# Attention weights applied in groups of heads, with filler matmuls, folded scan states and router scores held in PSUM

**Trace summary.** One profiled execution on the slowest core, in us unless ns is written; L12 is line 12 of the kernel. 1 busy time (PEld: TensorE's weight loads), 2 busy tenths in 40 slices (PEclk: granted clock), 3 DMA queues, 4 the chain that ended last, 5 costly groups with the idle time before them and its releaser, 6 DMA issues.

```text
span 241.4 us, 3529 instructions; the slowest of 8 cores (238.5 to 241.4 us)
## 1 busy us (share of the span) xinstructions
PE 192.8 (80%) x1266; PEld 130.3 (54%) x1266; DVE 178.7 (74%) x311; ACT 160.1 (66%) x249; POOL 130.0 (54%) x163
## 2 busy tenths in 40 slices
PE   6979687778754999979996556699867889889993
PEld 6847433345422459857864212543365648776871
DVE  4578899999999947894788873775563479686660
ACT  6279979995645325754653889998379984655451
POOL 4593999889975625997593306400001016553461
PEclk9997979999997699999999555999979999999998
DMA  5719993600000570007000000000000017002900
GB/s 117 197 14 190 291 310 88 271 0 0 3 0 3 108 240 0 3 3 230 35 0 3 0 1 0 1 3 0 0 0 3 1 33 233 0 3 41 241 6 22
DMA packets 7075, 16.24 MB, mean 67 GB/s; under 512 B 1185, under 2 KB 3090, under 8 KB 7058
## 3 DMA queue, kind: packets, MB, share of 16 engines
q1 hardware_dynamic: 7058, 16.02, 24.2%
HBM read 15.66 MB, written 0.36 MB: 66 GB/s over the span
## 4 chain that ended last, share of the span: by engine, by line
PE 35%; DVE 28%; ACT 13%; issue 9%; DMA 8%; POOL 4%; POOLq 1%; SPq 0%; DVEq 0%; ACTq 0%
PE pair L830 10%; DVE m_h L577 8%; PE pair L1207 5%; DMA m_b_sb<-b_rows 4%; PE bank L845 4%; PE bank L416 4%; ACT a_d L1189 3%; ACT a_d L1194 3%; DVE m_hc L584 3%; DMA e_c<-mix 3%; PE bank L1161 2%; PE bank L347 2%; DVE e_cu L931 2%; DVE a_d L1169 2%; ACT a_d L1185 2%
## 5 line engine op out<-in xcount | busy, mean ns | idle before, releaser
L905 POOL TENSOR_TENSOR e_h_lo<-e_h,e_h_hi 128x512 f16<-128x512 f32 (+1 forms) x36 | 40.0, 1114 | 44.9 <-ACT e_h_hi L885 44.9
L338 POOL TENSOR_TENSOR m_h<-m_b_sb,m_dx 128x512 f32<-128x512 f32 x30 | 39.7, 1350 | 7.2 <-DMA m_b_sb<-b_rows 3.8
L830 PE MATMUL pair<-e_x_hi,ew_gate_up_hi 128*128 128x256 f16 x136 | 37.2, 273 | 1.6 <-DVE e_h L917 0.8
L830 PE MATMUL pair<-e_x_hi,ew_gate_up_lo 128*128 128x256 f16 x136 | 37.1, 273 | 0.0
L830 PE MATMUL pair<-e_x_lo,ew_gate_up_hi 128*128 128x256 f16 x136 | 37.1, 273 | 0.0
L416 PE MATMUL bank<-m_hc,const_ident 128*128 128x512 f32 x64 | 33.3, 649 | 0.0
L577 DVE TENSOR_TENSOR_SCAN m_h<-pair,m_h 128x1024 f32<-128x1024 f32 x14 | 31.9, 2281 | 0.9 <-POOL m_h L338 0.9
L492 ACT ACTIVATE pair<-m_delta,mw_small 128x255 f32<-128x255 f32 x56 | 23.2, 461 | 7.9 <-DVE m_h L577 7.9
L879 ACT ACTIVATE pair<-pair 128x512 f32<-128x512 f32 x23 | 13.4, 581 | 16.9 <-PE pair L830 16.8
L885 ACT ACTIVATE e_h_hi<-e_h 128x512 f16<-128x512 f32 (+1 forms) x36 | 21.6, 600 | 3.2 <-DVE e_h L934 2.7
L1169 DVE TENSOR_SCALAR a_d<-bank 128x512 f32<-128x512 f32 x24 | 16.1, 687 | 10.0 <-PE bank L1161 8.2
(11 more groups left out here) (244 smaller groups left out, 425.8 us busy)
## 6 DMA issues: line engine op xcount, KB each, us to landing
e_c<-mix SPq DMA_DIRECT2D x13, 512.0 KB, 7.4
m_b_sb<-b_rows SPq DMA_DIRECT2D x7, 512.0 KB, 7.3
ew_raw_gate_up<-w_gate_up SPq DMA_DIRECT2D x4, 512.0 KB, 9.9
ew_raw_down<-w_down SPq DMA_DIRECT2D x2, 384.0 KB, 14.0
ew_raw_down<-w_down SPq DMA_DIRECT2D x1, 320.0 KB, 14.2
own_x<-x SPq DMA_DIRECT2D x2, 128.0 KB, 3.2
mw_in_w<-w_in_w SPq DMA_DIRECT2D x1, 256.0 KB, 3.6
m_b_sb<-b_rows SPq DMA_DIRECT2D x1, 256.0 KB, 6.5
```

The costliest lines, as they stand in the source:

```text
L338: ins = self.nc.gpsimd.tensor_tensor(self.h[:, pair % 4, :, c], self.b_sb[:, 2 * m:2 * m + 2], self.dx[:, b, c:c + 1].to_broadcast([P, 2, ...
L830: ins = self.nc.tensor.matmul(bank[:, k * T:(k + 1) * T], w[:, e, side], x[:, b], start=(i == 0), stop=(i == 2))
L905: self.nc.gpsimd.tensor_tensor(self.h_lo[:, k, own], self.h[:, k, own], self.h_hi[:, k, own], ALU.subtract).then_inc(self.s["h_lo_ready"], 1)
```

**Timings so far.**

- time, median of 3 runs: 243.62 us (242.97 to 244.04)
- the profiled execution: time, span of its slowest core: 243.15 us, 241.4 us
- spans of the 8 cores: 238.5 to 241.4 us
- mean granted TensorE clock, dies 0 and 1: 0.929, 0.924
- busy: TensorE, VectorE, ScalarE, GpSimd: 80%, 74%, 66%, 54%
- chain that ended last: TensorE, VectorE, ScalarE: 35%, 28%, 13%

**Reference program.**

```python
x = x + mamba(layernorm(x))             # scan over 256 tokens, 16 states of 256 channels
x = x + ffn(layernorm(x))               # 16 experts (top 8 by sigmoid scores + bias) and a shared one
x = x + shepard_attention(layernorm(x)) # 16 heads of 8 channels
x = x + ffn(layernorm(x))               # the same weights again

# shepard_attention, per head
sq = q2 + k2.T - 2 * Q @ K.T
W = (1e-4 + sqrt(max(sq, 0))) ** -2
out = (W / (1e-4 + W.sum(-1))) @ V      # then gated by G and projected
```

**Change tried.**

- The first batch's weighted sums of heads 4 to 15 no longer stand one by one behind the second batch's scores 1 to 12; they stand in three groups of four heads behind scores 5, 9 and 13. The second batch's scores rotate through four banks, not three.
- Filler matmuls are added: 6 and 8 around the first batch's query and key transposes, 2 behind each of its scores 0 to 12, 20 ahead of the second batch's transposes and 4 behind them, 20 in place of 12 ahead of its query and key transposes, 8 ahead of the first transposed router shares.
- The products of the last two pairs of states are added up by GpSimd (two halves into one), and TensorE adds one half each, behind the second and third up projections. The second batch's output projection and routing move one step later in the expert steps.
- Router scores and chosen scores lie in PSUM, and the first batch's choice is one block, ahead of a multiplication.
- In the first batch's attention ScalarE makes the upper halves of queries and keys, and VectorE sums the squares ahead of the lower halves. Some work of GpSimd stands elsewhere in its queue.

The diff, cut to its core:

```diff
+    def fold_states(self, g, pair):
+
+        g.eng.wait_ge(self.s["hc_ready"], pair + 1)
+        n0, n1 = (self.hc[:, pair % 2, n] for n in range(2))
+        self.nc.gpsimd.tensor_tensor(n0, n0, n1, ALU.add).then_inc(self.s["folded"], 1)
+
+    def add_folded(self, t, pair):
+
+        t.eng.wait_ge(self.s["folded"], t.next(self.s["folded"]))
+        last = pair % PAIRS == PAIRS - 1
+        ins = self.nc.tensor.matmul(self.y_ps[:], self.k.ident[:], self.hc[:, pair % 2, 0].rearrange("p c t -> p (c t)"), start=False, stop=last)
+        if last:
             ins.then_inc(self.s["y_ready"], 1)
 
     def project_out(self, t, b):
...
         self.stats, self.mv, self.nrm = sb("stats", [P, TT, 6]), sb("mv", [P, TT, 2]), sb("nrm", [P, 4, TT])
         self.xn = sb("xn", [P, TT, DM])
         self.x_hi, self.x_lo = sb("x_hi", [P, NB, T], FP16), sb("x_lo", [P, NB, T], FP16)
-        self.th, self.score, self.sel, self.left, self.chosen, self.comb = (
-            sb(n, [P, TT, 3 * NE if n == "comb" else NE]) for n in ("th", "score", "sel", "left", "chosen", "comb"))
+        self.sel, self.left, self.comb = (sb(n, [P, TT, 3 * NE if n == "comb" else NE]) for n in ("sel", "left", "comb"))
...
         a.eng.wait_ge(self.s["gates_ready"], a.next(self.s["gates_ready"]))
-        self.nc.scalar.activation(self.th[:].rearrange("p a e -> p (a e)"), self.t_ps[:, 0:TT * NE], ACT.Exp if by_exp else ACT.Tanh,
+        self.nc.scalar.activation(self.t_ps[:, TT * NE:2 * TT * NE], self.t_ps[:, 0:TT * NE], ACT.Exp if by_exp else ACT.Tanh,
                                   scale=-1.0 / W_SCALE if by_exp else 0.5 / W_SCALE).then_inc(self.s["th_ready"], 1)
 
...
             self.nc.vector.tensor_copy(self.qk[:, :, side, :, 0:DH], self.by_head(b, side)).then_inc(self.s["hi_ready"], 1)
 
+    def upper_on_scalar(self, a, b):
+        a.eng.wait_ge(self.s["qkvg_ready"], b + 1)
+        for side in range(2):
+            self.nc.scalar.activation(self.qk[:, :, side, :, 0:DH], self.by_head(b, side), ACT.Copy).then_inc(self.s["hi_ready"], 1)
+
...
 
+    def sum_squares(self, v, b):
+        v.eng.wait_ge(self.s["sq_ready"], v.next(self.s["sq_ready"]))
+        v.link(self.nc.vector.tensor_reduce(self.norms[:, 0], self.square[:].rearrange("p a (h d) -> p a h d", d=DH), AX.X, ALU.add))
+
     def squared_norms(self, v, b):
 
         nc, qk, norms = self.nc, self.qk, self.norms
-        v.eng.wait_ge(self.s["sq_ready"], v.next(self.s["sq_ready"]))
-        v.link(nc.vector.tensor_reduce(norms[:, 0], self.square[:].rearrange("p a (h d) -> p a h d", d=DH), AX.X, ALU.add))
         v.link(nc.vector.tensor_scalar(norms[:, 1], norms[:, 0], -0.5, None, ALU.mult))
         for side, at in ((0, 24), (1, 26)):
             ins = nc.vector.tensor_copy(qk[:, :, side, :, at], norms[:, 1, :, side * NH:(side + 1) * NH])
...
             mw = MambaWeights(nc, early, ctx)
             mamba = Mamba(nc, early, ctx, x_sb, mw, k, (pair0, pair1, *bank[4:8]), b_rows)
 
-        attention = Attention(nc, ctx, ctx, x_sb, aw, k, score_banks=((bank[5], bank[7], bank[2], bank[0]), (bank[5], bank[7], bank[4])), front_banks=((bank[5], bank[7]), (bank[2], bank[3])),
+        attention = Attention(nc, ctx, ctx, x_sb, aw, k, score_banks=((bank[5], bank[7], bank[2], bank[0]), (bank[5], bank[7], bank[4], bank[2])), front_banks=((bank[5], bank[7]), (bank[2], bank[3])),
                               av_banks=(bank[0:2], (bank[5], bank[7])), tail_banks=((bank[2], bank[3]), (bank[5], bank[7])))
         x_tiles, out_tiles = (a.rearrange("b (n p) d -> p (b n) d", p=P) for a in (x, out))
         FIRST, SECOND = 0, 1
...
+                    experts.make_pick(g)
                 if b == SECOND and m in (6, 7):
                     for half in range(2):
                         ew.lower_on_pool(g, m, half)
-            for half in range(2):
-                ew.lower_on_pool(g, 4, half)
+            ew.lower_on_pool(g, 4, 0)
+            for pair in (NB * PAIRS - 2, NB * PAIRS - 1):
+                mamba.fold_states(g, pair)
             for j in range(NB):
                 for s in range(STEPS):
+                    if j == 0 and s == 2:
+                        experts.norm_for_scalar(g)
                     experts.lower_h(g, j, s)
                     if j == 0 and s == 0:
...
                 if b == SECOND and m == 2:
                     t.eng.wait_ge(mamba.s["rows_ready"], NB)
                     experts.transpose_x(t)
-                if b == SECOND and m == 4:
+                if b == SECOND and m == 3:
+                    mamba.stay_busy(t, 8, mamba.t2)
                     experts.transpose_comb(t)
                 if pair < NB * PAIRS - 2:
...
                     mamba.stay_busy(t, 2, mamba.t2)
             t.eng.wait_ge(mamba.s["scanned"], NB * PAIRS)
             for s in range(STEPS):
-                experts.tensor_step(t, 0, s)
+                experts.up(t, 0, s)
                 if s == 1:
-                    mamba.add_states(t, NB * PAIRS - 2)
-                    mamba.add_states(t, NB * PAIRS - 1)
+                    mamba.add_folded(t, NB * PAIRS - 2)
                 if s == 2:
+                    mamba.add_folded(t, NB * PAIRS - 1)
+                if s == 5:
+                    experts.transpose_x(t)
+                if s == 6:
+                    experts.route(t, 1)
+                if s == 8:
+                    experts.transpose_comb(t)
+                experts.down_late(t, 0, s)
+                if s == 3:
                     t.eng.wait_ge(mamba.s["gate_ready"], NB)
                     mamba.project_out(t, SECOND)
-                if s == 4:
-                    experts.transpose_x(t)
-                if s == 5:
-                    experts.route(t, 1)
-                if s == 7:
-                    experts.transpose_comb(t)
             for s in range(STEPS):
                 if experts.picked(1, s):
                     experts.pick_c(t, 1, s)
...
                     attention.project(t, FIRST)
                 experts.down_late(t, 1, s)
             experts.down(t, 1, STEPS - 3)
+            mamba.stay_busy(t, 6, experts.t_ps)
             attention.transpose_qk(t, FIRST)
+            mamba.stay_busy(t, 8, experts.t_ps)
             for h in range(NH):
                 attention.score(t, FIRST, h)
-                if h == 4:
+                if h < 13:
+                    mamba.stay_busy(t, 2, experts.t_ps)
+                if h == 7:
                     experts.down(t, 1, STEPS - 2)
-                if h == 9:
+                if h == 10:
                     experts.down(t, 1, STEPS - 1)
-                if h == 11:
+                if h == 13:
                     experts.transpose_y(t, 1)
+            mamba.stay_busy(t, 20, bank[1])
             attention.transpose_z(t, SECOND)
+            mamba.stay_busy(t, 4, bank[1])
             attention.project(t, SECOND)
-            mamba.stay_busy(t, 12, bank[1])
+            mamba.stay_busy(t, 20, bank[1])
             attention.transpose_qk(t, SECOND)
             attention.weigh(t, FIRST, 0)
             for h in range(NH):
                 attention.score(t, SECOND, h)
-                if 1 <= h <= 12:
-                    attention.weigh_head(t, FIRST, h + 3)
+                if h in (5, 9, 13):
+                    attention.weigh(t, FIRST, (h - 1) // 4)
             attention.transpose_av(t, FIRST)
             mamba.stay_busy(t, 8, experts.y_ps)
...
                     experts.squash(a, by_exp=True)
                     ew.upper_and_scale_on_scalar(a, 6)
+                if b == SECOND and m == 4:
+                    experts.read_c(a, 0)
                 if b == SECOND and m == 5:
-                    experts.read_c(a, 0)
...
             mamba.silu_gate(a, SECOND)
             for j in range(NB):
                 for s in range(STEPS):
-                    if j == 0:
-                        if s == 3:
-                            mamba.update(a, SECOND)
-                        if s == 4:
-                            experts.normalise_on_scalar(a, 1)
-                        if s == 5:
-                            experts.upper_x(a, 1)
-                        if s == 6:
-                            experts.squash(a, by_exp=False)
-                        if s == 8:
-                            experts.upper_c(a, 1)
-                            experts.read_c(a, 1)
+                    if j == 0 and s == 6:
+                        experts.upper_x(a, 1)
                     if j == 1 and s == 7:
                         attention.squares_on_scalar(a, FIRST)
+                        attention.upper_on_scalar(a, FIRST)
                     experts.silu(a, j, s)
+                    if j == 0 and s == 3:
+                        mamba.update(a, SECOND)
...
                     v.eng.wait_ge(ew.bias_loaded, 16)
-                    experts.choose(v, 0, by_exp=True)
-                if b == SECOND and m == 5:
-                    experts.choose(v, 2)
```

(76 more changed lines are left out.)

2 lines of the change are left out of this document (1 added, 1 removed).

**Forecast.** The prediction took ScalarE to bound the attention, idle in three waits for VectorE's distances. From 243.6 us it took 5.75 us for the waits and 1 us for folds and earlier router shares: 236.9 us, range 233.5 to 240.8 us.

**After the run.** Change in run time: -4.1%.

The changed kernel takes 233.70 us (median of 4 runs, 233.16 to 234.01) where the kernel before takes 243.67 us on the same chip: a ratio of 0.9592 (95% interval 0.9562 to 0.9622), 10.0 us less. The profiled execution's slowest core has a span of 231.4 us, for 241.4 us before. One execution of a later run (260.32 us, with single heads) and one of the kernel before (257.36 us), in which one die showed a lower clock, are left out of the ratios.

A forecast was written before the change was run, and what follows sets the result against it.

The forecast's parts named there:

- The grouped sums: First batch's weighted sums in attention: three groups of four heads remove ScalarE's three waits before the second batch's roots, 5.75 us.
- The front: Up to the second batch's first silu: GpSimd's two folds and the earlier router shares together were credited with 1 us.
- The fillers: Filler matmuls on TensorE, 84 of them in attention at 0.24 us each: counted as nothing in the sum.
- the 14 fillers around the query and key transposes: First batch's attention: 0.24 us each, some 3 us, of which about 2 us stand in the way of the first score.
- faster scores: First batch's scores, where the clock is 0.50: they can give ScalarE back at most some 2 us.
- The way to a slower end: Attention's 84 fillers take twice 20 us if the clock stays at 0.50; kernel ends near 247 us; chance of slower 0.06.

**Why the prediction was right in its time and wrong in two of its terms.**

The time, 233.7 us, lies near the lower end of the range given (233.5 to 240.8 us) and 3.2 us under the predicted 236.9 us. One term was right, and two large ones were missed in opposite directions: 6.4 us more were gained ahead of the second batch's experts than counted, and 4.2 us were lost in the first batch's attention where nothing was counted. That the time still fell into the range is in part luck, as the one hides much of the other; without the fillers of the first batch's attention, which had no price in the sum, the kernel took 227.16 us, below the range.

**Main cause of the measured outcome.** Two things made the kernel faster: the weighted sums in groups of four heads (undone alone, the kernel took 240.62 us for 233.70 us, 6.9 us more), and the shorter choice of experts with its scores in PSUM (undone alone, 236.99 us, 3.3 us more). Against them stand the fillers in the first batch's scores: taken out alone, the kernel took 227.16 us, 6.5 us less.

**The grouped sums, predicted at 5.75 us: right.** The step was that the first batch's weighted sums, one head at a time, 1.05 us each in TensorE's queue, hold up the second batch's scores, and with them ScalarE; that four heads together take as long as one; and that ScalarE's waits of 0.57, 3.29 and 1.89 us ahead of the second batch's roots go, with nothing behind them to swallow the gain. After the change the four roots run in one piece of 7.31 us, and the way from the second batch's first root to the last layer's first silu is 24.90 us for 30.99 us before. With single heads put back alone, and the fourth score bank kept, the waits came back at 1.30, 3.29 and 1.88 us. Only the size of a group was missed: at a granted clock of 0.51 two of the three took 1.95 us and not 1.09 us, which cost ScalarE no wait. That heads in different columns run together is what the Trainium skill states in "TensorEngine Tiling (Array Packing)", section "Key Properties": different tiles can execute weight loads and matmuls in parallel. The trace of the kernel before agrees: 16 passes of four heads in 1.09 us, 4 passes of one head in 1.05 us.

**The front (all up to the second batch's first silu in the first expert layer), credited with 1 us for the folds and the earlier router shares together: mis-sized; 7.4 us were gained there.** The sum has no term for the router scores in PSUM and gives no reason for that. The rows were in the trace of the kernel before: operations of the first batch's choice on 32 elements that took 0.70 to 1.15 us, each ending together with a GpSimd operation. In PSUM they take 0.17 to 0.20 us. With the scores put back into SBUF alone, the second batch's first silu came 2.9 us later (103.27 us for 100.37 us) and the kernel took 3.3 us more. Another 2.1 us lie in TensorE's clock: before, TensorE waited 3.00 us for the shares, its clock fell, the last added states took 3.57 us for 1.88 us, and the first silu came 5.02 us behind the start of the last scan, for 2.88 us after. This part belongs to no single change: with the scores in PSUM, but the choice in its old order and without its 8 fillers, TensorE waits at most 1.81 us and the clock stays at 1.00; with the scores in SBUF, but the new order and the fillers, it waits 1.45 us for the shares and the clock stays at 1.00 as well. The earlier router shares, for which part of the credit was given, give nothing beside the scores in PSUM: in the old order the kernel took 232.96 us. The folds gave 1.1 us at their place and 0.6 us at the end, within the credit. The rest of the 7.4 us, some 1.3 us, was not taken apart, and is no more than the cores of one execution differ by there.

**The fillers, counted as nothing: wrong; those of the first batch's scores cost 6.5 us.** The price of the 14 fillers around the query and key transposes was seen and about right: they take 3.3 us (predicted 3 us), and the first distance comes 1.9 us later behind the squares with the fillers than without them (predicted about 2 us). The step that failed is the other side of the sum, that faster scores give some 2 us back to ScalarE, together with the 26 fillers between the scores, which were given no delay of their own at the full clock. They give nothing back: two fillers behind each head take 0.64 us of TensorE's queue, a head then starts every 0.96 us, and VectorE (0.69 us a head) and ScalarE wait for scores. With all 40 taken out, at a mean clock of 0.63, ScalarE waits 0.20 us at most between its roots, the first root comes 3.5 us sooner behind the squares and the last another 3.0 us sooner. The full clock was bought with a TensorE that is 100% busy, and that busy share says nothing of use. Against the kernel before, the loss in this stage is only 4.2 us (25.0 us from the squares to the last root for 20.8 us), since without the fillers the stage is 2.3 us shorter than before, 18.6 us. What of the change does that (casts moved to ScalarE, later down projections, a later update) was not taken apart.

**The way to a slower end** that was named, fillers that take 20 us of the queue at a clock that stays low, did not come about: the clock did rise, to 1.00 from 122 to 156 us. The harm came with the clock at 1.00.

**Not settled.** The 44 fillers around the second batch's transposes in attention were not tried alone. Of the 1.1 us gained in the last expert layer, 0.75 us lie between the second batch's first silu and its shares, where a choice falls (3.31 us for 4.06 us); the rest was not traced.

**What to carry to other kernels.**

Before a filler goes into an engine's queue, read who waits in that stage: where another engine sets the pace at the low clock too, fillers can be nothing but a delay, and a clock at 1.00 with TensorE 100% busy can be the slower kernel (233.70 us here, for 227.16 us without 40 of the fillers). Look for small VectorE operations that take several times what their size asks, and compare their ends with GpSimd's; moving one operand to PSUM took one of them from 0.70 to 0.19 us. Matmuls that use a quarter of the columns belong side by side in the queue (four heads in 1.09 us, one in 1.05 us), and grouped so that the work which another engine waits for comes first.

**What was not expected of the hardware.**

A TensorE at a mean clock of 0.63 through 14 us left ScalarE, which set the pace, with waits of 0.20 us at most, and the fillers that held it at full rate cost 6.5 us. With the sums grouped, TensorE had less work there, and its clock was about half from 160.5 to 174 us, where it had been at 1.00; ScalarE's four roots beside it ran without a wait. In the kernel before, waits ran through three engines: VectorE waited for GpSimd (3.65 us for four operations that need 0.74 us), TensorE waited 3.00 us for VectorE, and after its clock had fallen the next work took nearly twice as long (3.57 us for 1.88 us). And the order of operations hides such waits by chance: with the scores in SBUF, the choosing product took 1.15 us in the kernel before and 0.19 us in the new order, where it happened to start between two operations of GpSimd.
